# Common semaphore strides, fewer waits in the looped turns, and wait values set at the turn's top, in a gated delta-rule attention block with a mixture of experts

## The chip, the cores and the metric

One core of one Trainium2 chip. The time is device microseconds of the core, the median of several executions; the kernel before takes 1113.49 us (three runs, 1112.45 to 1115.27).

## The reference

One transformer layer on x of 4 x 256 tokens by 256 features, float32. The attention half is a linear attention with a delta rule: 16 heads, keys and values of 128, per token a decay and a write strength.

```python
h = _layernorm(x, axis=-1) * (1 + ca) + sa
q, k, v = (silu(causal_conv4(h @ W)) for W in (Wq, Wk, Wv))      # per head 128 wide
q, k = l2norm(q) * DK ** -0.5, l2norm(k)
def step(S, inp):
    qt, kt, vt, gt, bt = inp
    S = S * jnp.exp(gt)[..., None]
    err = jnp.einsum('bhk,bhkv->bhv', kt, S)
    delta = bt[..., None] * (vt - err)
    S = S + kt[..., None] * delta[:, :, None, :]
    return (S, jnp.einsum('bhk,bhkv->bhv', qt, S))
y = rmsnorm(o * silu(h @ Wg + bg)) * norm_w @ Wo
x = x + ga * y
x = x + gb * experts(_layernorm(x) * (1 + cb) + sb)              # 32 experts, top 8
```

## The kernel before

The attention is done in 32 units; a unit is one head for half of the tokens (512). The step over time is replaced by triangular systems over blocks of tokens that grow by doubling, in eight levels. Five engines each run their own program, and semaphores join them.

A unit goes through three stages that last one turn each, so every turn works on three units at once, and TensorE also begins a fourth. In the code `c` is the oldest unit, `b` the middle one, `a` the newest and `n` the one after. TensorE's program `body(c, b, a, n)` is an order written out by hand. It interleaves:

- for unit `b`: `products` (levels 1 to 7: keys by keys and queries, both scaled with the decays), `mult_1` and `mult_2` (the doubling of an inverse, with copies by ScalarE and VectorE between them), `turn_values`, and at the end `solve(b, 0)`;
- for unit `c`: `explain` and `solve` in alternation, `project_g`, `outputs`, `norm_columns`, `out_rows`;
- for unit `a`: `project_q`, `project_v`, `key_columns`, `own_keys`, `query_columns`, `products(a, 0)`; and for `n` last of all `project_k`.

TensorE's turns -3 to -1 and the last three are unrolled, and 29 turns run in a hardware loop over `j` (`pe.Fori`). VectorE, ScalarE and GpSimd loop in the same way over 30 turns (`pipeline`), SyncE over 29.

Each producer has a semaphore. `hsem(name, per)` gives it the number of steps that it counts in a unit (1, 2, 3, 4, 5, 6, 8, or 16 for a transfer). A wait for step k of unit u is for `nth(s, u, k)`: in an unrolled turn a constant, in a looped one `j * per + constant`, a value that the engine's queue must work out in a register before the wait. The queue also works out addresses that depend on `j`: `project` reads the half of the tokens that the unit stands for. `passed()` puts an increment of a semaphore that nobody waits for behind the waits of a step, so that they stand on an instruction of the queue, and not on the first matmul.

SyncE's queue loads in a written order: taps and weights of the four units and the eight decay tables of each unit (256 KB each). At its top, `load_cg(b)` waits for `s_sg`, ScalarE's gate of unit c, which follows `project_g`. The fourth decay load behind it is `load_decay(a, 1)`, `s_dec[1]`, and VectorE waits for that one at `scale(a, 1)` (L901), ahead of `fir_v`, `add_rows`, and the next turn's `norms`, `own_key` and `pick(b, 0)`, whose result TensorE wants at `mult_1(b, 0)`.

After the 32 units follow the sum with x, the second layer norm, the routing and the experts, which the change leaves alone.

Of the kernel before, what the change touches and what calls it, by code (L numbers as in the profile page):

```python
# [51 lines left out]
def build(nc, d, out):  # L52
    ctx = ExitStack()
    with ctx:
# [95 lines left out]
        PER = {}  # L150

        def hsem(name, per):
            s = sem(name)
            PER[id(s)] = per
            return s

# [23 lines left out]
        def nth(s, u, k, back=0):  # L180

            n = (u[1] - back + (id(s) in PRIMED)) * PER[id(s)] + k
            return max(n, 0) if u[0] is None else u[0] * PER[id(s)] + n

        with ExitStack() as heads:
# [28 lines left out]


            s_wk, s_wq, s_wv, s_wg = hsem("s_wk", 16), hsem("s_wq", 16), hsem("s_wv", 16), hsem("s_wg", 16)
            s_ck, s_cq, s_cv, s_cg = hsem("s_ck", 16), hsem("s_cq", 16), hsem("s_cv", 16), hsem("s_cg", 16)
            s_wo = hsem("s_wo", 16)
            s_dec = [hsem(f"s_dec{lv}", 16) for lv in range(LEVELS)]
# [9 lines left out]
            s_M, s_inv, s_inv5, s_dl = hsem("s_M", 5), hsem("s_inv", 1), hsem("s_inv5", 1), hsem("s_dl", 4)  # L229
# [3 lines left out]
            s_fk, s_fq, s_fv, s_scaled = hsem("s_fk", 3), hsem("s_fq", 3), hsem("s_fv", 3), hsem("s_scaled", 8)  # L233
            s_ev, s_sse, s_c, s_X, s_XT = hsem("s_ev", 6), hsem("s_sse", 1), hsem("s_c", 3), hsem("s_X", 6), hsem("s_XT", 5)
            s_x0, s_take, s_z, s_qn = hsem("s_x0", 1), hsem("s_take", 3), hsem("s_z", 1), hsem("s_qn", 2)
# [59 lines left out]
            with nc.Block() as block:  # L295
                @block.sync
                def _(sp):
# [43 lines left out]
                    def load_wk(u):  # L341
                        sp.wait_ge(s_pk, nth(s_pk, u, 1, 1))
                        weights(u, 0, s_wk)

                    def load_wq(u):
                        sp.wait_ge(s_pq, nth(s_pq, u, 1, 1))
                        weights(u, 1, s_wq)
# [44 lines left out]
                    load_wk(at(None, 1))  # L392
                    load_wq(at(None, 1))
# [9 lines left out]
                    def body(c, b, a, n, late=False):  # L403
# [5 lines left out]
                        if n:  # L409
                            load_ck(n)  # L410
                            if not (n[0] is None and n[1] == 1):
                                load_wk(n)
# [5 lines left out]
                        if n:  # L418
                            if not (n[0] is None and n[1] == 1):
                                load_wq(n)  # L420
# [37 lines left out]
                def _(pool):  # L458
# [13 lines left out]
                    def scale(u, lv):  # L472

                        pool.wait_ge(s_Q, nth(s_Q, u, 1))
                        pool.wait_ge(s_dec[lv], nth(s_dec[lv], u, 16))
# [48 lines left out]
                def _(act):  # L524
# [26 lines left out]
                    def tap_k(a):  # L551
                        act.wait_ge(s_ck, nth(s_ck, a, 16))
# [3 lines left out]
                    def tap_q(a):  # L556
                        act.wait_ge(s_cq, nth(s_cq, a, 16))
# [3 lines left out]
                    def tap_v(a):  # L561
                        act.wait_ge(s_cv, nth(s_cv, a, 16))
# [42 lines left out]
                    def rows(c, k):  # L605
# [4 lines left out]
                        last.then_inc(s_dl, 1)  # L610
# [3 lines left out]
                    def half_step(b, lv):  # L614

                        act.wait_ge(s_m1, nth(s_m1, b, lv + 1))
                        act.copy(M1[:, :, :], pm).then_inc(s_M, 1)  # L617

                    def gate(c):
                        act.wait_ge(s_cg, nth(s_cg, c, 16))  # L620
# [3 lines left out]
                    def out_scale(c):  # L624
                        act.wait_ge(s_wo, nth(s_wo, c, 16))
# [21 lines left out]
                    def half_step_5(b):  # L647
# [4 lines left out]
                        last.then_inc(s_M, 1)  # L652
# [113 lines left out]
                def _(dve):  # L766
# [82 lines left out]
                    def fir(a, acc, ps, k, tapped, done):  # L849

                        o, p_ = (z.rearrange("p (b t) -> p b t", b=BU) for z in (acc, ps))
                        for sh in (1, 2, 3):
                            if sh == 1:
                                dve.wait_ge(tapped, nth(tapped, a, 1))
                            else:
                                dve.wait_ge(done, nth(done, a, sh - 1))
                            dve.scalar_tensor_tensor(o[:, :, sh:], p_[:, :, 0:T - sh], cw[:, 4 * k + 3 - sh:4 * k + 4 - sh],  # L857
                                                     o[:, :, sh:], ALU.mult, ALU.add).then_inc(done, 1)
# [10 lines left out]
                    def norms(b):  # L869
# [4 lines left out]
                        if not (b[0] is None and b[1] == 0):  # L874
                            dve.wait_ge(s_kn, nth(s_kn, b, 1, 1))
# [8 lines left out]
                                          ALU.mult).then_inc(s_X, 1)  # L884

                    def own_key(b):

                        dve.wait_ge(s_diag, nth(s_diag, b, 1))
                        if not (b[0] is None and b[1] == 0):
# [4 lines left out]
                                            bM2[:, 0:NU * 32].rearrange("p (n i) -> p n i", n=NU)).then_inc(s_ev, 1)  # L894
# [9 lines left out]
                    def pick(b, lv):  # L904
# [11 lines left out]
                        last.then_inc(s_ev, 1)  # L916
# [7 lines left out]
                    def grow(b, lv):  # L924
# [7 lines left out]
                        dve.tensor_tensor(X[:, :, :], X[:, :, :], m2, ALU.subtract).then_inc(s_X, 1)  # L932

                    def turn(b, lv):

                        dve.wait_ge(s_X, nth(s_X, b, lv + 2))
                        if lv == 0 and not (b[0] is None and b[1] == 0):
                            dve.wait_ge(s_inv, nth(s_inv, b, 1, 1))
                        dve.transpose(XT.rearrange("p n j -> p (n j)"), X.rearrange("p n j -> p (n j)"))\
                           .then_inc(s_XT, 1)  # L940

                    def take(c, k):
# [6 lines left out]
                           .then_inc(s_take, 1)  # L949

                    def gated_output(c):

                        dve.wait_ge(s_o, nth(s_o, c, 1))
                        dve.wait_ge(s_sg, nth(s_sg, c, 1))
# [110 lines left out]
                def _(pe):  # L1065
# [38 lines left out]

                    def passed():

# [3 lines left out]
                    def project(u, w, ps):  # L1110

                        t0 = half_of(u) * TU
                        for c in range(DC):
                            last = pe.matmul(ps, wh[:, w, c, :], hT[:, c, bass.ds(t0, TU)],  # L1114
                                             start=c == 0, stop=c == DC - 1)
                        return last

                    def project_k(a):
                        pe.wait_ge(s_wk, nth(s_wk, a, 16))
# [12 lines left out]
                    def project_v(a):  # L1132
                        pe.wait_ge(s_wv, nth(s_wv, a, 16))
                        pe.wait_ge(s_fk, nth(s_fk, a, 3))
# [607 lines left out]
```

## Time and profile before

| | |
|---|---|
| median of three runs | 1113.49 us |
| the profiled execution's own time | 1107.3 us |
| its span, from the first to the last instruction | 1105.5 us |
| TensorE busy | 994.0 us (90%) |
| VectorE busy | 839.1 us (76%) |
| ScalarE, GpSimd busy | 589.6 us (53%), 306.7 us (28%) |
| mean DMA rate | 108 GB/s |
| mean granted TensorE clock | 0.951 |

The profile counts as busy only what the engines compute. Instructions of the queues (waits, register arithmetic, branches) are no busy time; a query by line shows them, as `PEldq` for TensorE and `DVEq` for VectorE. The records of a float32 matmul of the program are several, each a weight load (`PEld`) and a multiplication (`PE`).

### The profile page before, as it was taken

What the parts mean: (1) busy time and instruction counts of PE and PEld (TensorE: products, weight loads), DVE (VectorE), ACT (ScalarE), POOL (GpSimd) and SP (SyncE); (2) the same over time, 40 slices, a digit from 0 to 9 for tenths busy, and PEclk for the clock granted to TensorE, in tenths of its full rate; (3) what the DMA queues carried; (4) which work ended last, traced back from release to release, by engine and by line L of the source; (5) the groups of instructions that cost most, each with busy time, mean ns of one, the idle gap of its engine ahead of it and who ended that gap; (6) DMA issues with size and microseconds to landing.
All of it is one profiled execution on the core that took longest, in us unless ns stands there. A gap on an engine that the chain in (4) does not pass through costs nothing. (4 is left out here: it accounts for less than half of the span.)

```text
span 1105.5 us, 60272 instructions
## 1 busy us (share of the span) xinstructions
PE 994.0 (90%) x23240; PEld 617.0 (56%) x23240; DVE 839.1 (76%) x2127; ACT 589.6 (53%) x1826; POOL 306.7 (28%) x368
## 2 busy tenths in 40 slices
PE   6347899999999999999999999999999884899997
PEld 5124566666666666666656566656666552544445
DVE  4877688888888888888888888878888744667772
ACT  1224366666666666666656566666666631333320
POOL 2021234433333333344333333333333410000000
PEclk9856899999999999999999999999999976899999
DMA  4043433333333333333333333433334320055551
GB/s 132 10 155 106 143 103 102 119 112 101 100 104 108 114 112 116 111 102 117 109 108 100 101 106 116 110 112 107 116 103 111 100 62 20 1 184 192 188 181 39
DMA packets 98067, 119.76 MB, mean 108 GB/s; under 512 B 26448, under 2 KB 58576, under 8 KB 98032
## 3 DMA queue, kind: packets, MB, share of 16 engines
q1 hardware_dynamic: 98032, 119.26, 35.7%
q8 instruction: 26, 0.43, 0.2%
q14 instruction: 9, 0.07, 0.0%
HBM read 113.85 MB, written 5.37 MB: 108 GB/s over the span
## 5 line engine op out<-in xcount | busy, mean ns | idle before, releaser
L1114 PE MATMUL pX<-hT,wh 128*128 (+1 forms) x512 | 262.6, 637 | 34.0 <-DVE Kr L857 15.7
L479 POOL TENSOR_TENSOR KQ<-dec,Q 128x256 f32<-128x256 f32 x256 | 203.4, 821 | 145.0 <-DMA dec<-decay_dram 70.6
L902 DVE TENSOR_TENSOR KQ<-dec,K 128x512 f32<-128x512 f32 x256 | 181.4, 719 | 26.0 <-issue 23.3
L1114 PEld LDWEIGHTS pX<-hT,wh 128*128 128x128 f32 x512 | 89.8, 195 | 115.9 <-issue 114.4
L609 ACT COPY dl<-pM 64x128 f32<-64x128 f32 x256 | 66.1, 258 | 105.4 <-PE pM L1272 99.8
L617 ACT COPY M<-pM 128x128 f32<-128x128 f32 x128 | 34.1, 266 | 146.3 <-PE pM L1235 144.7
L499 POOL TENSOR_TENSOR rms<-ms,halfs 128x4 f32<-128x4 f32 x32 | 32.2, 1008 | 227.0 <-DVE ms L970 227.0
L932 DVE TENSOR_TENSOR X<-X,pM 128x128 f32<-128x128 f32 x128 | 36.5, 285 | 74.8 <-PE pM L1253 74.8
L1235 PE MATMUL pM<-X,A 32*32 32x32 f32 x5120 | 74.5, 195 | 11.0 <-DVE Aq L915 5.4
L1235 PEld LDWEIGHTS pM<-X,A 32*32 32x32 f32 x5120 | 57.1, 108 | 48.6 <-issue 42.8
L494 POOL TENSOR_TENSOR rqs<-sse,halfs 128x4 f32<-128x4 f32 x32 | 32.2, 1007 | 181.0 <-DVE t L960 181.0
L1201 PEld LDWEIGHTS pW<-KQ 128*32 128x32 f32 x5120 | 58.7, 113 | 42.4 <-issue 38.6
L1201 PE MATMUL pW<-KQ 128*32 128x32 f32 x5120 | 74.3, 200 | 3.2 <-issue 2.0
L857 DVE SCALAR_TENSOR_TENSOR Kr<-pX,cw,Kr 128x510 f32<-128x510 f32 (+2 forms) x96 | 71.4, 743 | 7.5 <-ACT Kr L554 5.2
L857 DVE SCALAR_TENSOR_TENSOR Vr<-pX,cw,Vr 128x510 f32<-128x510 f32 (+2 forms) x96 | 71.4, 744 | 2.3
L857 DVE SCALAR_TENSOR_TENSOR Qr<-pX,cw,Qr 128x510 f32<-128x510 f32 (+2 forms) x96 | 71.4, 743 | 2.3
L1253 PEld LDWEIGHTS pM<-M,XT 32*32 32x32 f32 x4096 | 44.8, 107 | 44.9 <-issue 42.1
L1253 PE MATMUL pM<-M,XT 32*32 32x32 f32 x4096 | 59.3, 195 | 7.2 <-ACT M L617 4.9
L1599 DVE TENSOR_TENSOR hw<-rl,cwb 128x1024 f32<-128x1024 f32 x32 | 39.2, 1224 | 33.6 <-ACT rl L1510 33.5
L1272 PE MATMUL pM<-R,XC 64*64 64x128 f32 x512 | 57.5, 297 | 5.5 <-issue 1.8
L1664 PE MATMUL pM<-hw,w 128*128 128x512 f32 x128 | 60.2, 594 | 0.6 <-DVE hw L1601 0.6
L915 DVE COPY_PREDICATED A<-masks,pW 128x64 f32<-128x64 int32 x160 | 39.3, 246 | 20.8 <-PE pW L1201 11.6
(212 smaller groups left out, 1890.6 us busy)
## 6 DMA issues: line engine op xcount, KB each, us to landing
dec<-decay_dram SPq DMA_DIRECT2D x256, 256.0 KB
wh<-Wh_dram SPq DMA_DIRECT2D x128, 128.0 KB, 3.6
cwb<-route_dram SPq DMA_DIRECT2D x32, 512.0 KB, 3.9
wo<-Wo_dram SPq DMA_DIRECT2D x32, 128.0 KB, 5.6
w<-w_dram SPq DMA_DIRECT2D x64, 64.0 KB, 2.0
decay_dram<-lev SPq DMA_DIRECT2D x8, 256.0 KB, 4.5
decay_dram<-lev SPq DMA_DIRECT2D x1, 2048.0 KB, 9.0
lev<-wmod_dram SPq DMA_DIRECT2D x1, 1536.0 KB, 6.3
```

The costliest lines, as they stand in the source:

```text
L479: pool.tensor_tensor(later(KQ[:, lv, 1, :], s), later(dec[:, lv, :], s), later(Q[:, :], s), ALU.mult).then_inc(s_qscaled, 1)
L609: last = act.copy(dl[lane(p), 2 * (k // 2) + (p ^ k % 2), :], bC[lane(p), 0:P])
L857: dve.scalar_tensor_tensor(o[:, :, sh:], p_[:, :, 0:T - sh], cw[:, 4 * k + 3 - sh:4 * k + 4 - sh], o[:, :, sh:], ALU.mult, ALU.add).then_i ...
L902: dve.tensor_tensor(KQ[:, lv, 0, :], dec[:, lv, :], K[:, :], ALU.mult).then_inc(s_scaled, 1)
L915: last = dve.copy_predicated(to[k], m, ps[:, :, k, :, :])
L1114: last = pe.matmul(ps, wh[:, w, c, :], hT[:, c, bass.ds(t0, TU)], start=c == 0, stop=c == DC - 1)
L1201: last = pe.matmul(ps[32 * q:32 * q + 32, n * 32:(n + 1) * 32], kq[:, 0, t0:t0 + 32], mv_[:, :, m0:m0 + 16 // s, 1, :], start=True, stop=True)
L1235: last = pe.matmul(bM1[r, n * 32:(n + 1) * 32], A[r, lv, n, :], X[r, n, :], start=True, stop=True)
L1253: last = pe.matmul(bM2[r, c], XT[r, n, :], M1[r, n, :], start=True, stop=True)
L1272: last = pe.matmul(bC[r, 0:P], XC[r, k, :], R[r, k, :], start=True, stop=True)
L1599: dve.tensor_tensor(hw[k][:, :], rl[k][:, :], cwb[k][:, :], ALU.mult).then_inc(s_cm[k], 1)
L1664: last = pe.matmul(pY[hf][:, :], w2[k][:, :], hw[k][:, hf * HALF:(hf + 1) * HALF], start=False, stop=stop, skip_group_check=True)
```

## The change

`hsem(name, steps, per)` now has a stride of its own: semaphores with 3 to 6 steps in a unit count in strides of 8, as those with 8 steps do, and their last step adds what is left (`step_of`). So one register serves the same step of many semaphores. In looped turns (`looped(u)`) waits are left out that follow from other waits; the unrolled turns keep them. `products` loses its `passed()`. And TensorE's loop begins with `prepare(j)`, which works out the wait values and the addresses of the projections; where they are wanted later in the turn they are in registers.

```diff
+        SHARED = 8
+        STEPS, PER = {}, {}
+        def hsem(name, steps, per=None):
             s = sem(name)
-            PER[id(s)] = per
+            STEPS[id(s)], PER[id(s)] = steps, per or steps
             return s
+        def count(s, k):
+            return PER[id(s)] if k == STEPS[id(s)] else k
+        def step_of(s, k):
+            return count(s, k) - count(s, k - 1) if k > 1 else count(s, k)
         def nth(s, u, k, back=0):
-            n = (u[1] - back + (id(s) in PRIMED)) * PER[id(s)] + k
+            n = (u[1] - back + (id(s) in PRIMED)) * PER[id(s)] + count(s, k)
+        def looped(u):
+            return u[0] is not None
...
-            s_m1, s_m2, s_solve, s_explain = hsem("s_m1", 6), hsem("s_m2", 5), hsem("s_solve", 4), hsem("s_explain", 3)
+            s_m1, s_m2, s_solve, s_explain = hsem("s_m1", 6, SHARED), hsem("s_m2", 5, SHARED), hsem("s_solve", 4, SHARED), hsem("s_explain", 3, SHARED)
...
-                        act.copy(M1[:, :, :], pm).then_inc(s_M, 1)
+                        act.copy(M1[:, :, :], pm).then_inc(s_M, step_of(s_M, lv))
...
                     def own_key(b):
-                        dve.wait_ge(s_diag, nth(s_diag, b, 1))
+                        if not looped(b):
+                            dve.wait_ge(s_diag, nth(s_diag, b, 1))
...
                     def scale(u, lv):
-                        dve.wait_ge(s_K, nth(s_K, u, 1))
-                        dve.wait_ge(s_dec[lv], nth(s_dec[lv], u, 16))
-                        if not (u[0] is None and u[1] == 0):
+                        if lv == 0 or not looped(u):
+                            dve.wait_ge(s_K, nth(s_K, u, 1))
+                        dve.wait_ge(s_dec[lv], nth(s_dec[lv], u, 1))
+                        if not looped(u) and u[1] > 0:
                             dve.wait_ge(s_prod, nth(s_prod, u, lv + 1, 1))
...
+                    def columns_of(u, c):
+                        t0 = half_of(u) * TU if looped(u) else (u[1] >> 4) * TU
+                        return hT[:, c, bass.ds(t0, TU)]
+                    def prepare(j):
+                        for n in range(1, 2 * SHARED + 1):
+                            pe.to_reg(j * SHARED + n)
+                        for n in range(16, 80, 16):
+                            pe.to_reg(j * 16 + n)
+                        for n in range(1, 4):
+                            pe.to_reg(j + n)
+                        for off in (0, 2, 3):
+                            for c in range(DC):
+                                pe.lower_ap_or_imm(columns_of(at(j, off), c))
...
                     def project_q(a):
-                        pe.wait_ge(s_wq, nth(s_wq, a, 16))
+                        pe.wait_ge(s_wq, nth(s_wq, a, 1))
                         if not (a[0] is None and a[1] <= 1):
                             pe.wait_ge(s_sg, nth(s_sg, a, 1, 2))
-                        if not (a[0] is None and a[1] == 0):
+                        if not looped(a) and a[1] > 0:
                             pe.wait_ge(s_fq, nth(s_fq, a, 3, 1))
                     def project_v(a):
-                        pe.wait_ge(s_fk, nth(s_fk, a, 3))
+                        if not looped(a):
+                            pe.wait_ge(s_fk, nth(s_fk, a, 3))
                     def project_g(c):
-                        pe.wait_ge(s_acc1, nth(s_acc1, c, 1, 1))
+                        if not looped(c):
+                            pe.wait_ge(s_acc1, nth(s_acc1, c, 1, 1))
...
                     def products(b, lv):
-                        pe.wait_ge(s_scaled, nth(s_scaled, b, lv + 1))
+                        if lv == 3 or not looped(b):
+                            pe.wait_ge(s_scaled, nth(s_scaled, b, lv + 1))
                         pe.wait_ge(s_qscaled, nth(s_qscaled, b, lv + 1))
-                        if lv < 2:
-                            ...
-                        elif lv < 7:
-                            pe.wait_ge(s_ev, nth(s_ev, b, lv))
-                        else:
-                            pe.wait_ge(s_l5, nth(s_l5, b, 1))
-                        passed()
+                        if lv == 1 and looped(b):
+                            pe.wait_ge(s_l7, nth(s_l7, b, 1, 1))
+                        if not looped(b):
+                            ...
                     def mult_1(b, lv):
-                        pe.wait_ge(s_X, nth(s_X, b, lv + 1))
-                        if lv < SMALL:
+                        if lv > 0 or not looped(b):
+                            pe.wait_ge(s_X, nth(s_X, b, lv + 1))
+                        if lv == 0 or lv < SMALL and not looped(b):
                             pe.wait_ge(s_ev, nth(s_ev, b, lv + 2))
...
                     def solve(c, k):
-                            pe.wait_ge(s_inv5, nth(s_inv5, c, 1))
-                            pe.wait_ge(s_R, nth(s_R, c, 1))
+                            if not looped(c):
+                                pe.wait_ge(s_inv5, nth(s_inv5, c, 1))
+                                pe.wait_ge(s_R, nth(s_R, c, 1))
...
                     with pe.Fori(0, UNITS - 3) as j:
+                        prepare(j)
                         body(at(j, 0), at(j, 1), at(j, 2), at(j, 3))
```

The left-out parts do the same for the other semaphores, the other `then_inc` of a step in the middle, and the waits of `norms`, `gated_output`, `key_columns`, `mult_2`, `explain`, `outputs`, `turn_values` and `out_rows`. SyncE's waits stay as many as they were, and the two first loads of the weights ahead of its loop stay in the same place.

## Rows read from the trace of the kernel before

**Rows 1.** The page: span and busy times.
```profile
span 1105.5 us, 60272 instructions
PE 994.0 (90%) x23240; PEld 617.0 (56%) x23240; DVE 839.1 (76%) x2127; ACT 589.6 (53%) x1826; POOL 306.7 (28%) x368
```

**Rows 2.** Windows, width, then busy times, clock: 28 looped turns, the shortest, two neighbours.
```profile
143.70:855.34 711.64, 688.69 (x19825) 440.77 (x19825) 587.99 (x1591) 463.86 (x1540) 259.20 (x308) 1.00 0.37 109
143.70:168.84 25.14, 24.46 (x709) 15.67 (x709) 20.24 (x53) 16.50 (x55) 8.75 (x11) 1.00 0.38 104
549.45:574.65 25.20, 24.60 (x709) 15.72 (x709) 20.12 (x53) 16.25 (x56) 9.13 (x11) 1.00 0.38 103
574.65:600.40 25.75, 24.62 (x709) 15.72 (x709) 20.96 (x58) 16.58 (x57) 9.27 (x11) 1.00 0.36 108
```

**Rows 3.** Timeline of TensorE's matmuls in one turn: start, us, group, idle before.
```profile
501.50 0.43 PE L1289 MATMUL pM<-dl,A 64*64 64x128 f32 x4
502.01 1.98 PE L1114 MATMUL pX<-hT,wh 128*128 x4
504.71 0.91 PE L1201 MATMUL pW<-KQ 128*32 128x32 f32 x64
505.55 0.66 PE L1285 MATMUL pM<-dl,A 128*64 128x128 f32 x8
506.13 0.45 PE L1253 MATMUL pM<-M,XT 32*32 32x32 f32 x32
506.86 0.69 PE L1114 MATMUL pX<-hT,wh 128*128 x1 [0.27 <-issue]
...
510.11 0.45 PE L1253 MATMUL pM<-M,XT 32*32 32x32 f32 x32
510.49 0.44 PE L1289 MATMUL pM<-dl,A 64*64 64x128 f32 x4
510.86 0.46 PE L1201 MATMUL pW<-KQ 128*32 128x32 f32 x32
511.24 0.45 PE L1235 MATMUL pM<-X,A 32*32 32x32 f32 x32
...
523.29 0.46 PE L1201 MATMUL pW<-KQ 128*32 128x32 f32 x32
523.93 1.98 PE L1114 MATMUL pX<-hT,wh 128*128 x4 [0.19 <-issue]
525.84 0.46 PE L1201 MATMUL pW<-KQ 128*32 128x32 f32 x32
```

**Rows 4.** TensorE's queue ahead of the projection at 506.86, by line (ns min/median/max).
```profile
L1125 PEldq ALU_OP  x1: 32/32/32, 506.2 to 506.2; - x1
L1127 PEldq EVENT_SEMAPHORE  x1: 51/51/51, 506.3 to 506.3; - x1
L1129 PEldq ALU_OP  x1: 32/32/32, 506.4 to 506.4; - x1
L1114 PEldq FUSED_REGOPS  x3: 51/51/59, 506.5 to 506.9; - x3
L1114 PEldq ALU_OP  x1: 36/36/36, 506.7 to 506.7; - x1
```

**Rows 5.** TensorE's queue behind the loop's branch, in the shadow of the projection at 523.93.
```profile
L1405 PEldq FUSED_REGOPS  x1: 50/50/50, 524.4 to 524.4; - x1
```

**Rows 6.** Waits in 28 looped turns (total us, times, longest): VectorE; SyncE's queue.
```profile
DVE KQ L902 <- issue: 23.3, 24, 2.5
...
SPq L312 <- ACT SG L622: 167.7, 28, 6.6
```

**Rows 7.** One turn's transfers as SyncE issues them; VectorE's wait at L901 in it.
```profile
556.58 0.33 SPq L324 DMA_DIRECT2D cg<-cw_dram  x1
...
563.26 1.60 SPq L330 DMA_DIRECT2D dec<-decay_dram  x2
...
L901 DVEq EVENT_SEMAPHORE  x1: 1660/1660/1660, 567.7 to 567.7; - x1
```

More of the change, by code:

```diff
@@ L339, in taken, with load_wk, load_wq @@
                         sp.wait_ge(s_qscaled, nth(s_qscaled, u, lv + 1))
-                    def load_wk(u):
+                    def load_wk(u, ahead=False):
+                        if u[0] is None and u[1] == 1 and not ahead:
+                            return
                         sp.wait_ge(s_pk, nth(s_pk, u, 1, 1))
                         weights(u, 0, s_wk)
-                    def load_wq(u):
+                    def load_wq(u, ahead=False):
+                        if u[0] is None and u[1] == 1 and not ahead:
+                            return
                         sp.wait_ge(s_pq, nth(s_pq, u, 1, 1))
@@ L410, in body @@
                             load_ck(n)
-                            if not (n[0] is None and n[1] == 1):
-                                load_wk(n)
+                            load_wk(n)
                         if a:
@@ L418, in body @@
                         if n:
-                            if not (n[0] is None and n[1] == 1):
-                                load_wq(n)
+                            load_wq(n)
                         if a:
@@ L1155, in key_columns @@
                     def key_columns(a):
-                        pe.wait_ge(s_sqk, nth(s_sqk, a, 1))
+                        if not looped(a):
+                            pe.wait_ge(s_sqk, nth(s_sqk, a, 1))
                         if not (a[0] is None and a[1] == 0):
@@ L1240, in mult_1 @@
                                                      X[p0:p0 + 32, n, :], start=True, stop=True)
-                        last.then_inc(s_m1, 1)
+                        last.then_inc(s_m1, step_of(s_m1, lv + 1))
                     def mult_2(b, lv):
                         pe.wait_ge(s_M, nth(s_M, b, lv))
-                        pe.wait_ge(s_XT, nth(s_XT, b, lv))
+                        if lv > 1 or not looped(b):
+                            pe.wait_ge(s_XT, nth(s_XT, b, lv))
                         passed()
@@ L1265, in solve @@
                         else:
[L1266 to L1267 removed]
+                            if not looped(c):
+                                pe.wait_ge(s_inv5, nth(s_inv5, c, 1))
+                                pe.wait_ge(s_R, nth(s_R, c, 1))
                             pe.wait_ge(s_ms, nth(s_ms, c, 2, 1))
@@ L1290, in explain @@
                                                  dl[lane(b_), 2 * blk + b_, :], start=True, stop=True)
-                        last.then_inc(s_explain, 1)
+                        last.then_inc(s_explain, step_of(s_explain, k + 1))
                     def outputs(c):
-                        pe.wait_ge(s_wide, nth(s_wide, c, 1))
+                        if not looped(c):
+                            pe.wait_ge(s_wide, nth(s_wide, c, 1))
                         pe.wait_ge(s_dl, nth(s_dl, c, 4))
@@ L1306, in turn_values @@
                         pe.wait_ge(s_V, nth(s_V, b, 1))
-                        pe.wait_ge(s_acc0, nth(s_acc0, b, 1, 2))
+                        if not looped(b):
+                            pe.wait_ge(s_acc0, nth(s_acc0, b, 1, 2))
                         for slot in range(NU):
@@ L1320, in out_rows @@
                             pe.wait_ge(s_z, nth(s_z, c, 1))
-                            pe.wait_ge(s_won, nth(s_won, c, 1))
-                            if c[0] is not None or c[1] + 1 < UNITS:
+                            if not looped(c):
+                                pe.wait_ge(s_won, nth(s_won, c, 1))
+                            if not looped(c) and c[1] + 1 < UNITS:
                                 pe.wait_ge(s_R, nth(s_R, c, 1, -1))
```

91 lines of the change are left out of this document (47 added, 44 removed).

## The prediction

> **What bounds the kernel now.** I read the page first. TensorE is busy for 90% of the span, the other engines for 76% and less [rows 1]. The chain of waits that the page prints runs through the experts alone and says nothing of the part that changes, so I went on by windows. Of the 1105.5 us, 28 looped turns take 711.64, or 25.42 us each, at a granted clock of 1.00, the full 2.4 GHz; the shortest takes 25.14 [rows 2]. TensorE counts as busy for 24.6 us of a turn and VectorE for 21.0 (587.99 / 28). So TensorE sets the turn, and the question is what lies between its matmuls, which a busy time whose ends are modelled does not tell.
>
> The timeline does, read by starts. The same kind of group takes different times until the next one starts. A `mult_2` (L1253, 32 records) is followed after 0.38 us at 510.11, but after 0.73 us at 506.13, where `project_q` comes next. An `explain` (L1289) takes 0.37 us at 510.49, and 0.51 us at 501.50 ahead of `project_g`. A `products` (L1201) takes 0.38 us at 510.86, and 0.64 us at 523.29 ahead of `project_k` [rows 3]. The long ones stand ahead of projections, where the queue has the most to do. Queried by line, the stretch ahead of 506.86 shows five register instructions and one wait from 506.2 on; the third of the fused ones, at 506.9, is the second address, behind the first load [rows 4]. That is six in 0.6 us, thus 0.10 us each, though they last only 32 to 59 ns. Elsewhere a group has one or two of them in front, and they hide: an instruction of the queue runs as soon as the group before is handed over, while the array still works on that.
>
> **The gain on TensorE.** Per looped turn, each priced as the long distance less the short one [rows 3]:
> - `project_q`: 0.73 - 0.38 = 0.35 us. Its values and both addresses are then in registers, one of three waits is gone.
> - `project_k`: 0.64 - 0.38 = 0.26; a wait of two semaphores stays, so 0.24.
> - `project_g`: 0.51 - 0.37 = 0.14; one wait stays and can ride on the first load.
> - `products` 2 and 3 stand back to back, 64 records in 0.84 us (504.71 to 505.55), where 2 x 0.38 = 0.76 would do: 0.08. Here the queue has a sum and two waits between groups of one shape, and keeps one or none.
> - `solve(b, 0)`: three queue instructions become two, one at 0.10 [rows 4]. `products(b, 6)`: three become none; I take 0.03.
>
> Sum 0.94 us. All other edits on TensorE (a wait less ahead of `mult_1`, `mult_2`, `explain`, `outputs`) I cost at nothing: the 0.37 and 0.38 us of [rows 3] already have a sum and one or two waits in them, so the matmuls of the group before hide these. If that cover were gone, they would give 0.1 each, some ten in a turn; that they give nothing is the lower bound. No dropped wait can stall anything, as the awaited thing is implied by a later one.
>
> **The price: the block at the turn's top.** `prepare` sets 16 + 4 + 3 values and six addresses. One fused instruction does several steps: behind the branch a single one of 50 ns stands for the copy of j, the product j x 8 and a sum [rows 5]. From 32-36 ns for one step and 50 for three I take 8 ns a step, and 0.06 us until the next instruction. The values are 25 steps; in fives that is 5 or 6 instructions of 0.13 us, 0.7. The addresses now take twelve instructions in a turn, four each for three projections (those ahead of 506.86 are one such set); shifts and masks may not fuse, so I leave ten, 1.0 us. Block: 1.7 us. Bounds: 1.4, if all packs tightly; 5.0, if each of about 50 steps stands alone at 0.10.
>
> What covers it is `project_k`: it starts at 523.93 and the next group at 525.84, 1.91 us [rows 3]. The queue is past branch and fused instruction at 524.4 + 0.05, 0.55 us in [rows 5]. After the change it no longer has address work there, and reaches the branch some 0.27 us sooner (two instructions ahead of the first load that the array no longer waits for, and one behind it). Then two waits of `products(b, 1)` take 0.2. Free: 1.91 - 0.28 - 0.20 = 1.43 us. So 1.7 - 1.43 = 0.27 us show; I take 0.25, with 0 and 3.5 as ends.
>
> **What is late next: a decay table.** VectorE waits in 24 of 28 looped turns, 23.3 us in all and up to 2.5, before L902, put down to "issue" [rows 6]; by line it is the wait at L901, 1.66 us long at 567.7 [rows 7], that is `scale(a, 1)` for the transfer of `s_dec[1]`. SyncE's queue stands 6 us a turn at its first load until `s_sg` comes (167.7 / 28 [rows 6]), then issues: 556.58 the first, 563.26 the decay of level 1, 6.7 us later [rows 7], and the wait ends at 567.7 + 1.7 = 569.4. TensorE forgives about as much as that: the turn with this wait took 25.20 us, but the one behind it 25.75 [rows 2], since `pick(b, 0)` then came late for `mult_1(b, 0)`. This is where the 25.42 - 25.14 = 0.28 us of a mean turn go today. After the change TensorE's need for `pick(b, 0)` moves up by 0.94 - 0.25 a turn. The transfer moves up only by what is gained ahead of `s_sg` (0.14, less the block) and by two or three register instructions of SyncE at 0.08 that the common strides save. VectorE saves about 0.05 by its shorter wait. So VectorE is later by some 0.35 us against TensorE, in a turn that is at the edge about every second time: half of it shows, 0.17 us. Ends: 0, and 0.6, if every turn becomes bound by that chain.
>
> **Sum.** 0.94 - 0.25 - 0.17 = 0.52 us a turn, times 29 looped turns 15.1 us. The six unrolled turns lose `passed()` in `products`, below 0.5 us together; the experts are untouched. The profiled execution had a span of 1105.5 and took 1107.3 us itself; 1107.3 - 15.3 = 1092.0. The median shown is 6.2 above it, so the same sum gives 1098.
>
> **A rule against it.** The groups after which the next starts 0.73, 0.64 and 0.51 us later [rows 3] show a queue that is not ahead of the array. The Trainium skill, "Advanced Engine Details and Errata", section "Sequencer and Instruction Queues", has engine instructions read and queued while control work goes on, and a depth of 64 for TensorE; a queue that deep would be far ahead, register work would cost nothing, and the time would stay 1113. This case's rows disagree for six queue instructions in a row, and agree for one or two.
>
> **The rivals.**
> - *All of it arrives* (0.15): the block hides wholly and the decay table does not bite, 0.94 x 29 = 27 us, 1086. For it: 1.4 us would fit in 1.43. Against: VectorE's wait stands in 24 turns of 28.
> - *The decay chain takes the place* (0.15): the turns are bound by `s_sg`, SyncE, the transfer, VectorE. They then gain only what this chain gains, 0.15 to 0.3 us, 4 to 9 us, 1107. For it: the wait of up to 2.5 us and the 25.75 turn. Against: the shortest turns bear a wait too.
> - *Nothing* (0.10): register work is merely moved from one bare place to another, 0.94 of gain against 0.94 of block or stalls; or the gaps ahead of projections are the array's own. 1113. Against the latter: the queue works until right before the first load [rows 4].
> - *Slower* (0.10): the block doesn't pack. At 0.10 us a step, 50 steps are 5.0 us, of which 3.5 are bare: 0.94 - 3.5 = -2.6 us a turn, 75 us, 1188. It decides from a block of 1.43 + 0.94 = 2.4 us on, some 24 instructions. For it: three of the five register instructions ahead of 506.86 are not fused [rows 4]. Against: waits, a shift or a mask stand between those, and the values of the block have none between them.
> - *The forecast* (0.50): 0.25 to 0.7 us a turn, 7 to 20 us.
>
> **How the numbers follow.** The likeliest is 1098; its own range is 1093 to 1106. Toward the others I go down to 1086, the whole gain, and up to 1110, which takes in the decay chain and part of "nothing"; out of it remain most of "nothing" and "slower". 0.3% is 3.3 us, about what a measurement of this kernel can tell. Faster: 0.50 + 0.15 + 0.15 less a little = 0.79; same 0.11; slower 0.10.
>
> **What the profile after should show.** By starts: the group ahead of `project_q` takes 0.38 us and not 0.73, that ahead of `project_k` 0.40, that ahead of `project_g` 0.37. Behind the branch stand 13 to 17 register instructions in a row; the distance from `project_k` to `products(b, 1)` grows from 1.91 to 2.1 or 2.2 us. The shortest turn takes 24.4 to 24.6 us, the mean 24.9. VectorE's wait at L901's counterpart grows from 0.8 us a turn to over 1. The forecast is wrong if the block takes more than 2.4 us, if `project_k`'s shadow ends earlier than I count, or if turns no longer differ, because one chain outside TensorE sets them all.

## The result, and the profile of the changed kernel

The changed kernel takes 1080.4 us, the median of four executions (1077.3 to 1086.1), against 1113.3 (1112.5 to 1115.3) before: a ratio of 0.971, interval 0.967 to 0.975. A later set of six executions of the same program gave 1090.3 (1084.7 to 1094.9) against 1113.8, 0.979 (0.975 to 0.983). The first profiled execution took 1079.8 us. Ratios leave disturbed executions out, the medians below do not, so one or two of them differ a little. The forecast was 1098, with 1086 to 1110: right in sign, too slow, and the first result lies below the range; the later one lies inside it.

The page of the changed kernel, its span and busy times, beside [rows 1]:

```profile
span 1077.9 us, 58183 instructions
...
PE 979.4 (91%) x23240; PEld 609.4 (57%) x23240; DVE 839.3 (78%) x2127; ACT 588.6 (55%) x1826; POOL 306.3 (28%) x368
```

Every engine does the same work; 2089 instructions are gone, all of queues. The windows of the changed kernel, as in [rows 2] (28 looped turns, one of the shortest turns, one of the long ones):

```profile
143.60:834.08 690.48, 676.87 (x19835) 437.05 (x19824) 587.42 (x1591) 462.70 (x1539) 258.83 (x308) 1.00 0.38 112
218.97:243.00 24.03, 24.03 (x720) 15.54 (x708) 20.50 (x57) 16.39 (x55) 9.27 (x11) 1.00 0.40 111
538.46:563.82 25.36, 24.27 (x721) 15.62 (x708) 21.19 (x59) 16.39 (x56) 9.26 (x11) 1.00 0.38 110
```

The 28 turns gained 21.2 us (0.76 each), the part behind them 6.4 (250.2 to 243.8), the part ahead 0.1: 27.6 us of span. The shortest turn went from 25.14 to 24.03, so 1.11 us; the mean, 24.66, stands 0.63 above the shortest, where it stood 0.28 above before. More was won on TensorE than forecast, and more of it was lost to waits.

TensorE's matmuls of the shortest turn, the lines that answer to [rows 3]:

```profile
218.60 0.46 PE L1241 MATMUL pW<-KQ 128*32 128x32 f32 x32
218.99 1.98 PE L1149 MATMUL pX<-hT,wh 128*128 x4
220.91 0.46 PE L1241 MATMUL pW<-KQ 128*32 128x32 f32 x32
...
221.68 0.44 PE L1333 MATMUL pM<-dl,A 64*64 64x128 f32 x4
222.05 1.98 PE L1149 MATMUL pX<-hT,wh 128*128 x4
...
224.71 0.76 PE L1241 MATMUL pW<-KQ 128*32 128x32 f32 x64
225.40 0.66 PE L1329 MATMUL pM<-dl,A 128*64 128x128 f32 x8
225.99 0.45 PE L1295 MATMUL pM<-M,XT 32*32 32x32 f32 x32
226.37 1.98 PE L1149 MATMUL pX<-hT,wh 128*128 x4
```

Read by starts: ahead of `project_k` 0.39 us (was 0.64), of `project_g` 0.37 (0.51), of `project_q` 0.38 (0.73), the pair of `products` 0.69 (0.84). And `project_k` is followed after 1.92 us (1.91 before): the block at the top costs nothing. TensorE's queue behind one branch, by line:

```profile
L1452 PEldq COMPARE_BRANCH  x1: 213/213/213, 513.7 to 513.7; - x1
L1452 PEldq FUSED_REGOPS  x1: 68/68/68, 513.9 to 513.9; - x1
...
L1133 PEldq FUSED_REGOPS  x2: 69/72/74, 514.1 to 514.2; - x2
...
L1135 PEldq FUSED_REGOPS  x1: 96/96/96, 514.4 to 514.4; - x1
...
L1140 PEldq ALU_OP  x5: 36/36/36, 514.5 to 515.2; - x5
L1140 PEldq FUSED_REGOPS  x3: 74/74/79, 514.6 to 515.3; - x3
...
L1223 PEldq EVENT_SEMAPHORE  x1: 51/51/51, 515.4 to 515.4; - x1
```

Eleven instructions in 1.3 us. Twenty-three wait values are three of them, the six addresses eight. The queue is through at 515.46; the first load of `products(b, 1)` starts at 515.61.

Two lines of the waits in the looped turns answer to [rows 6]. The wait for the decay table now rides on VectorE's instruction, and so is put down to the transfer. It is 0.96 us a turn, where [rows 6] had 0.83. The second line is TensorE's wait ahead of `mult_1`:

```profile
DVE KQ L921 <- DMA dec<-decay_dram: 26.9, 27, 1.9
...
PE pM L1276 <- DVE Aq L934: 10.0, 19, 0.7
```

The first of these waits is for `load_decay(a, 1)`, the third decay load behind `load_cg(b)` and not the fourth: the order is 4, 3, 1.

### The profile page after: what moved, and what is told of

Same layout as the page of the kernel before. It is cut to its first block and busy times, and to the rows that moved or that the text cites. A ratio compares the mean times of both kernels' runs of the same rounds, so it can differ in the third digit from the quotient of the medians.

```text
span 1077.9 us, 58183 instructions
## 1 busy us (share of the span) xinstructions
PE 979.4 (91%) x23240; PEld 609.4 (57%) x23240; DVE 839.3 (78%) x2127; ACT 588.6 (55%) x1826; POOL 306.3 (28%) x368
## 5 line engine op out<-in xcount | busy, mean ns | idle before, releaser
L921 DVE TENSOR_TENSOR KQ<-dec,K 128x512 f32<-128x512 f32 x256 | 184.6, 731 | 29.1 <-DMA dec<-decay_dram 29.1
L1241 PEld LDWEIGHTS pW<-KQ 128*32 128x32 f32 x5120 | 55.4, 112 | 40.6 <-issue 36.2
L1241 PE MATMUL pW<-KQ 128*32 128x32 f32 x5120 | 70.0, 200 | 3.0 <-issue 1.2
L958 DVE STREAM_TRANSPOSE XT<-X 128x128 f32<-128x128 f32 x160 | 49.1, 307 | 2.3
```

The source lines that it names most:

```text
L921: dve.tensor_tensor(KQ[:, lv, 0, :], dec[:, lv, :], K[:, :], ALU.mult).then_inc(s_scaled, 1)
L1241: last = pe.matmul(ps[32 * q:32 * q + 32, n * 32:(n + 1) * 32], kq[:, 0, t0:t0 + 32], mv_[:, :, m0:m0 + 16 // s, 1, :], start=True, stop=True)
```

## The experiments

For each profiled execution: the 28 looped turns, their mean, the shortest, and what comes behind them. Each ratio is to the executions of the kernel before in the same set, whose medians lie between 1108.2 and 1115.0 us.

| kernel | median us | ratio (95%) | 28 turns | mean | shortest | behind |
|---|---|---|---|---|---|---|
| before | 1113.3 | | 711.6 | 25.42 | 25.14 | 250.2 |
| after | 1080.4 | 0.971 (0.967-0.975) | 690.5 | 24.66 | 24.03 | 243.8 |
| after, second set | 1090.3 | 0.979 (0.975-0.983) | 695.4 | 24.83 | 24.03 | 244.9 |
| no `prepare` | 1092.6 | 0.981 (0.974-0.987) | 699.9 | 25.00 | 24.63 | 245.9 |
| looped waits kept | 1093.5 | 0.973 (0.963-0.983) | 697.9 | 24.93 | 24.14 | 245.8 |
| strides only | 1112.7 | 0.998 (0.992-1.004) | 708.7 | 25.31 | 25.03 | 256.7 |
| `passed()` back | 1086.3 | 0.978 (0.970-0.987) | 695.2 | 24.83 | 24.03 | 242.9 |
| 12 increments more | 1134.0 | 1.016 (1.010-1.022) | 738.3 | 26.37 | 25.64 | 249.7 |
| decay 1 ahead of 4 | 1138.2 | 1.023 (1.013-1.034) | 744.4 | 26.59 | 24.58 | 251.4 |
| the same in before | 1152.4 | 1.036 (1.027-1.044) | 758.8 | 27.10 | 25.67 | 248.8 |
| decay 1 at the top | 1075.3 | 0.965 (0.961-0.969) | 682.1 | 24.36 | 24.07 | 253.9 |
| the same in before | 1109.5 | 0.995 (0.991-0.999) | 705.7 | 25.20 | 25.15 | 254.4 |
| decay 1 and taps at the top | 1065.5 | 0.955 (0.950-0.961) | 672.6 | 24.02 | 23.99 | 247.0 |
| 16 increments ahead of all | 1091.4 | 0.980 (0.975-0.986) | 694.5 | 24.80 | 24.14 | 244.7 |

### The parts of the change

**Without `prepare`.**

```diff
                     with pe.Fori(0, UNITS - 3) as j:
-                        prepare(j)
                         body(at(j, 0), at(j, 1), at(j, 2), at(j, 3))
```

> The changed kernel without the block at the turn's top: strides and dropped waits stay, values and addresses are worked out where they are used again. Theory Q (the gain is register work of TensorE's queue that moved from bare places into the shadow of project_k): the distances ahead of project_q, project_k and project_g grow again by 0.2 to 0.35, 0.1 to 0.2 and 0.1 us, the shortest turn goes from 24.03 to 24.5 or 24.7 us, the time to 1090 to 1097 us. Rival W (the gain is the waits that are gone, and the block is indifferent): shortest turn below 24.2 us, time within 4 us of 1080.

The shortest turn is 0.60 us longer, the mean 0.17 to 0.34. By starts (medians over the turns), the distance ahead of `project_q` is 0.63 us here and 0.38 with `prepare`, ahead of `project_k` 0.62 and 0.39, ahead of `project_g` 0.41 and 0.37. In the shortest turn `prepare` is worth what it removes; in the mean turn half of it or more is lost again.

**All looped waits kept**, strides and `prepare` as in the change (each `if not looped(...)` ahead of a wait made true).

> The changed kernel with every wait of before kept in the looped turns of all engines; strides, block at the top and products without passed() stay. Theory Q: no address work ahead of the projections, so most of the gain stays; two waits more ahead of products(b, 1) outlast the shadow of project_k by 0.1, the pairs of products lose 0.1 to 0.2, shortest turn 24.2 to 24.5 us, time 1084 to 1092 us. Rival W: nearly all of the gain is lost, 1100 us or more.

The shortest turn is 0.11 longer: with the values in registers a wait costs TensorE little. The median lies 3 us above that of the second set, and the spread is wide (1076.8 to 1095.2), so the median decides nothing finer.

**Strides only**: waits kept, `passed()` back, no `prepare`.

> Common strides alone: every wait of before, no block at the top, passed() back in products. Theory Q: fewer values to work out, but those that lie bare ahead of the projections are mostly addresses, so little changes: shortest turn 24.9 to 25.14 us, time 1104 to 1113 us. Rival (the shared registers themselves are the gain): below 1095 us.

0.998, no difference that can be told; the shortest turn gains 0.11. Of the shortest turn's 1.11 us the common strides alone give 0.11, the dropped waits with the dropped `passed()` 0.40 more, and `prepare` on top 0.60.

**`passed()` back in `products`**, all else as in the change.

> The changed kernel with passed() back in products, in looped and unrolled turns. Theory Q: a wait that stood on the first weight load stands on an instruction of the queue again; hidden wherever shapes change, bare between products 2 and 3 (0.05 to 0.1 us), shortest turn 24.03 to 24.2 us, time 1080 to 1086 us.

The shortest turn stays at 24.03, and the median lies between the two sets of the changed kernel. `passed()` costs nothing that can be told.

**Twelve more instructions at the turn's top.**

```diff
                         prepare(j)
+                        for _ in range(12):
+                            pe.sem_inc(s_passed, 1)
```

> The changed kernel with twelve increments of an idle semaphore on TensorE's queue right behind the block at the turn's top. In the trace of the changed kernel the queue is ready only 0.1 us before project_k ends. Theory Q: at 0.06 to 0.1 us each they add 0.6 to 1.1 us to the distance from project_k to products(b, 1), of which up to 0.4 is taken back at the wait ahead of mult_1(b, 0); time 1080 + 29 x 0.3 to 0.7, 1089 to 1101 us. Rival (the queue is far ahead of the array): no change, 1080 us.

TensorE's matmuls in this kernel: `project_k` and what follows it.

```profile
536.59 1.98 PE L1149 MATMUL pX<-hT,wh 128*128 x4
540.15 0.46 PE L1241 MATMUL pW<-KQ 128*32 128x32 f32 x32 [1.58 <-POOL KQ L495]
```

3.56 us where it was 1.92: 1.64 us bare here, and much the same in every turn (3.52 to 3.69 us); the shortest and mean turns are 1.61 and 1.71 longer. I had expected 0.6 to 1.1 us, part of it taken back at `mult_1(b, 0)`, and 1089 to 1101 us in all; nothing of it came back. The trace names GpSimd as the releaser, since a wait for it stands last in the queue; but the increments occupy the queue until the very end. The queue ends 1.79 us behind the branch in the changed kernel and 3.53 here, 0.145 us for each increment (which lasts 51 ns). Some 0.1 us of `project_k`'s shadow was left over. So the block of the change ends just inside it, and another instruction costs 0.1 us or more in each turn: the rival "slower", which decides from some 24 instructions, had the mechanism right; the block has 11, and with 12 more the kernel is slower than before.

### Where the mean turn's excess comes from

**The table of level 1 loaded ahead of levels 4 and 3**, in the changed kernel and in the one before.

```diff
                         if a:
+                            load_decay(a, 1)
                             load_decay(a, 4)
                             load_decay(a, 3)
...
                             load_cv(a)
-                            load_decay(a, 1)
```

> The changed kernel with SyncE's load of the decay table of level 1 ahead of those of levels 4 and 3 (first of the decays in its turn, some 3 us sooner). Theory D (the 0.63 us that a mean turn is above the shortest come from VectorE's wait for that table and then TensorE's wait ahead of mult_1(b, 0)): VectorE's wait falls from 27 us to near 0, the mean turn comes to 24.1 to 24.3 us, time 1080 - 10 to 16, 1064 to 1070 us. Rival (another chain, or the transfers are late whatever the order): within 4 us of 1080.

> The kernel before with the same move of the level 1 load. Theory D: at most the 0.28 us that its mean turn is above its shortest come back, 29 x 0.28 = 8 us, 1105 us. If the prediction's term for the decay table were a cost of the change alone, nothing comes, 1113 us.

Both are slower than without the move, by 4 to 5% and by 3.6%, against what I expected. Two waits in the looped turns of the changed kernel with the move:

```profile
ACT Vr L580 <- DMA cw<-cw_dram: 63.4, 26, 3.8
...
DVE A L934 <- PE pW L1241: 38.4, 34, 3.1
```

VectorE's wait for the table is gone. The second line is VectorE waiting for TensorE's `products`, now late (1.0 us in the changed kernel). And ScalarE now waits for `s_cv`, the taps of the values: 63.4 us, where the changed kernel shows

```profile
ACT Vr L580 <- DMA cw<-cw_dram: 15.0, 17, 1.9
```

The taps are 2 KB. Issued behind two tables and three weight matrices (896 KB) they land 4.6 us after their issue in the changed kernel, and 5.5 us with the third table ahead of them; those of keys and queries, ahead of the tables, take 1.6. On SyncE the taps' issue also comes 1.0 us later behind the turn's first load (7.0 us, was 6.0). So how long a transfer takes to land depends on what was issued ahead of it. The Trainium skill, "DMA: Bandwidth & Descriptors", section "Queues, rings and completion order", has each DMA engine consume the descriptors of a ring in ring order; the taps' landing agrees. That the taps are what costs the 4 to 5% is read from the waits; no run moved them in this order alone.

**The same table at the very top of the turn**, ahead of the wait for `s_sg`, in both kernels.

```diff
                     def body(c, b, a, n, late=False):
+                        if a:
+                            load_decay(a, 1)
                         if b:
                             load_cg(b)
...
                             load_cv(a)
-                            load_decay(a, 1)
```

> The kernel after, with the load of the level-1 decay table as the first thing of SyncE's turn, ahead of its wait for s_sg. The table is free there: both engines have read the old one by the end of the turn before. Theory D (what the mean turn has above the shortest, 0.63 us, is the chain s_sg, SyncE, five tables one behind the other, VectorE): VectorE's wait for the table (26.9 us in 28 turns) is gone, the tables behind it are shorter by one, mean turn 24.2 to 24.45 us, shortest 24.0, median 1068 to 1075 us. Theory R (the written order is tight everywhere; moving this table ahead of level 4 and 3 behind s_sg cost 52 us, and here too the wait only goes to another transfer): mean turn 24.7 or more, median 1080 to 1100.

> The same move in the kernel before, where the mean turn is only 0.28 us above the shortest. Theory D: mean turn 25.42 to 25.2, median 3 to 8 us below the kernel before. Theory R: not faster. If this gains as much as the move in the kernel after, the change did not bring the table nearer to the edge, and my account of the 0.17 us was wrong in kind.

Now VectorE's wait for the table is gone, and TensorE's ahead of `mult_1` with it. The mean turn is 24.36, 0.29 above the shortest, and the median 1075.3 us. What is left above the shortest stands elsewhere: the wait of TensorE's `products` for GpSimd's scaled queries, 0.3 us in 2 turns in the changed kernel, is here

```profile
PEld pW L1242 <- POOL KQ L496: 12.9, 17, 0.8
```

In the kernel before the mean falls from 25.42 to 25.20, 0.05 above the shortest, and the ratio is 0.995. So the table cost 0.2 us a turn before and 0.3 to 0.5 after the change.

**The taps of the values too**, behind those of the queries.

```diff
                             load_cq(a)
+                            load_cv(a)
...
-                            load_cv(a)
```

> As the one with the table at the turn's top, and the taps of the values (2 KB) loaded behind those of the queries instead of behind two tables and two weights. Theory: a 2 KB transfer issued behind the tables lands 4.6 us later, one issued ahead of them 1.6 us later; ScalarE's wait for the taps (15.0 us in 17 turns) goes. If ScalarE's wait mattered for the turn, 1 to 4 us below the one with the table alone; if not, the same.

Windows of this kernel, the 28 turns and one of them:

```profile
139.24:811.81 672.57, 672.57 (x19835) 435.05 (x19824) 587.77 (x1594) 465.72 (x1538) 258.71 (x308) 1.00 0.39 115
643.70:667.69 23.99, 23.99 (x717) 15.53 (x708) 20.96 (x59) 16.63 (x56) 9.25 (x11) 1.00 0.39 116
```

Every turn takes 23.99 to 24.05, TensorE counts as busy for all of the 672.57 us, and its wait for GpSimd is gone. 1065.5 us (1056.6 to 1069.6), ratio 0.955: the version that beats both kernels, by two loads moved in SyncE's order. It gained 10 us on the table alone, more than the 1 to 4 I gave it. The whole excess of the mean turn, 0.63 to 0.80 us in the changed kernel, was these two transfers.

### Outside the loop

The part behind the loop became 6.4 us shorter, with hardly an edit in it. In the 14 profiles it takes 242.9 to 256.7 us, so it is a term of its own: with the table at the top it is 10 us longer than in the changed kernel (253.9, at a mean granted clock of 0.89, against 0.92), which eats part of what the loop gains there. Until the last `out_rows` starts, the three unrolled turns take 74.7 us before and 67.0 after; the experts 175.5 and 176.8. TensorE's matmuls of the kernel before, the lines with a pause put down to "issue" in the middle of a group and the part of the group ahead:

```profile
870.92 0.38 PE L1235 MATMUL pM<-X,A 32*32 32x32 f32 x20
872.66 0.31 PE L1235 MATMUL pM<-X,A 32*32 32x32 f32 x12 [1.36 <-issue]
...
881.19 0.32 PE L1201 MATMUL pW<-KQ 128*32 128x32 f32 x13
883.53 0.77 PE L1201 MATMUL pW<-KQ 128*32 128x32 f32 x51 [2.02 <-issue]
...
891.92 0.34 PE L1235 MATMUL pM<-X,A 32*32 32x32 f32 x18 [0.51 <-DVE X L932]
893.65 0.32 PE L1235 MATMUL pM<-X,A 32*32 32x32 f32 x14 [1.39 <-issue]
```

A fourth of 1.64 us follows at 899.44. No wait and no register work stands there, and none of the 28 looped turns has such a pause. The changed kernel has two:

```profile
859.41 0.32 PE L1241 MATMUL pW<-KQ 128*32 128x32 f32 x13 [0.77 <-ACT AqT L719]
860.38 0.38 PE L1241 MATMUL pW<-KQ 128*32 128x32 f32 x19 [0.65 <-issue]
...
870.51 0.32 PE L1295 MATMUL pM<-M,XT 32*32 32x32 f32 x15
872.06 0.33 PE L1295 MATMUL pM<-M,XT 32*32 32x32 f32 x17 [1.23 <-issue]
```

**Sixteen increments at the start of TensorE's program**, where it waits anyway: only the place of the later code changes.

```diff
+                    for _ in range(16):
+                        pe.sem_inc(s_passed, 1)
                     pe.wait_ge(s_gx, 1)
```

> The kernel after with 16 increments of a semaphore that nobody waits for at the start of TensorE's program, in time in which it waits anyway: all later code lies 16 instructions further on. Theory F (the idle time of 0.8 to 3.5 us in the middle of TensorE's groups, found only in the unrolled turns, comes of where the code lies): the loop stays as it is (28 turns 690 us, shortest 24.0), the idle stretches of the last three turns stand at other matmuls, and the part behind the loop moves by some us either way; median 1075 to 1088. Theory C (they are chance of one execution, or belong to fixed instructions): they stand at the same matmuls, or nowhere.

TensorE's matmuls of this kernel at the same two groups:

```profile
864.20 0.26 PE L1241 MATMUL pW<-KQ 128*32 128x32 f32 x5 [0.78 <-ACT AqT L719]
865.34 0.44 PE L1241 MATMUL pW<-KQ 128*32 128x32 f32 x27 [0.88 <-issue]
...
875.48 0.26 PE L1295 MATMUL pM<-M,XT 32*32 32x32 f32 x7
877.00 0.18 PE L1295 MATMUL pM<-M,XT 32*32 32x32 f32 x1 [1.26 <-issue]
```

The pause stands behind the 5th matmul of the group and not the 13th, and behind the 7th and not the 15th. Eight matmuls, each with its load, are 16 instructions: the pause belongs to a place in the code, and moved back by as many instructions as I had put in front. The median is 1091.4, outside the 1075 to 1088 that I expected.

**The changed kernel once more.**

> The changed kernel itself once more, on another chip or at another time, with a second profile. If the 16 instructions of padding in the run before cost anything (1091 us there), this one comes at 1077 to 1084 us. If chip or hour decide that, it may come at up to 1095. Theory F: the pauses in the unrolled turns stand behind the same matmul as in the first profile (the 13th of a products group, the 15th of a mult_2 group). Theory C: elsewhere. The mean looped turn of the first profile, 24.66 us, should return within 0.15 us if it is a property of the kernel.

The lines behind the pauses, of this second profile:

```profile
870.94 0.38 PE L1241 MATMUL pW<-KQ 128*32 128x32 f32 x19 [0.66 <-issue]
...
882.34 0.33 PE L1295 MATMUL pM<-M,XT 32*32 32x32 f32 x17 [0.95 <-issue]
```

The same matmuls, 19 and 17 left of 32. So chance does not choose the places, and my "below 0.5 us" for the unrolled turns is out. It does have a part in the lengths. Ahead of the loop the first profile has the first two of these lines, the second profile the other two, at the same matmuls:

```profile
99.97 0.32 PE L1295 MATMUL pM<-M,XT 32*32 32x32 f32 x13 [0.73 <-issue]
143.25 0.45 PE L1241 MATMUL pW<-KQ 128*32 128x32 f32 x28 [0.54 <-issue]
...
102.93 0.32 PE L1295 MATMUL pM<-M,XT 32*32 32x32 f32 x13 [2.57 <-issue]
148.12 0.45 PE L1241 MATMUL pW<-KQ 128*32 128x32 f32 x28 [2.45 <-issue]
```

Of the 10.8 us of span between the two profiles 4.9 lie in the loop, 4.9 ahead of it (143.6 to 148.5) and 1.0 behind. Ahead of it, TensorE's pauses put down to "issue" from 98 us on sum to 5.4 us in the first and 10.8 in the second, which is the whole difference there. The mean looped turn came back 0.17 us longer (within 0.15 expected): VectorE's wait for the table is 32.4 us and not 26.9, ScalarE's for the taps 21.1 and not 15.0; why these transfers came later is open. The 16 increments are not needed for a time of 1091.

**What TensorE waits for in the pauses** can be seen in the DMA view, which lists a kind of queue that it calls `instruction`. The first line is the page's, the same in both kernels, the second of the changed kernel's looped turns; the kernel before has none of these packets in its looped turns:

```profile
q8 instruction: 26, 0.43, 0.2%
...
q8 instruction: 1, 0.02, 0.0%
```

Each of these packets is 16 KB. Twelve of them start between 860.5 and 951.3 us of the kernel before, while TensorE goes through 2747 instructions, one for every 250, and each other engine through less than 200. And TensorE's pauses end a fixed time behind the landing of one:

| kernel | packet starts, takes | landed | TensorE goes on | later by |
|---|---|---|---|---|
| before | 869.79, 1.54 | 871.33 | 872.66 | 1.33 |
| before | 880.73, 1.33 | 882.06 | 883.53 | 1.47 |
| before | 890.90, 1.17 | 892.08 | 893.65 | 1.58 |
| before | 897.18, 0.95 | 898.13 | 899.44 | 1.31 |
| after | 857.97, 0.94 | 858.92 | 860.38 | 1.47 |
| after | 869.64, 0.94 | 870.58 | 872.06 | 1.48 |

In the 14 profiles 90 pauses of over 0.4 us stand in the middle of a group, none of them in a looped turn. Every one ends 1.1 to 1.6 us behind the landing of such a packet, and on either side of the loop they are multiples of 256 of TensorE's instructions apart. So the pauses are, by all that the traces show, TensorE waiting for its own code; no run changed how that is loaded. Why one packet comes late and the next in time is open, and so is why the places with a pause changed between the two kernels. Of the 7.7 us that the last three turns became shorter, 4.5 are pauses (6.4 before, 1.9 after); the rest goes with the granted clock, whose mean over them is 0.83 before and 0.89 after.

## Why the prediction was wrong

By its own sum the profiled execution should have gained 15.3 us (0.52 x 29 is 15.1; the forecast took off 15.3 and doesn't say where the 0.2 come from); it gained 27.5, and in the second set 16.8. Three terms failed: the block's cost, the part outside the loop put at next to nothing, and the offset of the median. Two more were too small, the gain on TensorE (0.94 us a turn for 1.11) and the loss to the decay table (0.17 for 0.35); in the first set they cancel. By steps, in us a looped turn:

| step | predicted | measured |
|---|---|---|
| `project_q`, `project_k`, `project_g` | 0.35, 0.24, 0.14 | 0.38, 0.22, 0.15 |
| pair of `products` | 0.08 | 0.14 |
| `solve(b, 0)`, `products(b, 6)` | 0.10, 0.03 | 0.16, 0.04 |
| other edits | 0 | 0.06 at two groups; -0.04 in small differences |
| gain on TensorE | 0.94 | 1.11 |
| block at the top, bare | 0.25 | 0 |
| decay table and what hangs on it | 0.17 more | 0.35 and 0.52 more |
| net | 0.52 | 0.76 and 0.59 |
| unrolled turns and all behind, in all | < 0.5 | 6.4 and 5.3 |

- **The places of the gain** were read rightly: long distance less short one gave the three projections within 0.03 us. Two short groups were undersized by 0.06 each. For the pair of `products` I took 2 x 0.38 us as the floor, and it takes 0.69. `solve(b, 0)` I priced by one instruction at 0.10 us; in the run with twelve increments more each took 0.145.
- **The block** was the step that failed in the loop: 0.25 us a turn were to show, and none did. I took 16 instructions and 1.7 us; it has 11 in 1.3. The method (so many instructions by the distance of two) was right at 0.12 us each, the packing of steps into them was not: I took five or six for the wait values, it needed three. With 1.43 us of free shadow the block vanished. The rival "all arrives" had said that.
- **The decay chain** was named rightly and undersized by half. I reasoned that VectorE is late by 0.35 us and that half of it shows. But TensorE's need moved up by the full 1.11, and a second transfer of the same burst, the taps, was late too; I had left it out. [rows 6, 7] showed the wait for the table alone; with it removed, ScalarE's wait for the taps grew from 15.0 to 24.0 us, and moving them gained 10 us.
- **The unrolled turns** I took as untouched, by their edits. The part behind the loop came 6.4 us shorter, the last three turns 7.7 (74.7 to 67.0), mostly by pauses in which TensorE waits for its code. That this was a gain is luck: no view of the kernel before could say which way it would go, and with the strides alone the part is 6.5 us longer than before. It did show them, and I read only looped turns.
- **The offset** of 6.2 us between the profiled execution and the median did not carry over: the changed kernel's profiled execution, 1079.8, is level with its median, 1080.4. The forecast for the profiled execution was 1092.0. The offset accounts for a third of the 18 us by which I missed the first median, the part behind the loop for another third, the loop for the rest.
- **The rule of a queue of 64**: the Trainium skill, "Advanced Engine Details and Errata", section "Sequencer and Instruction Queues", gives the depth; that register work would then be free and the change worth nothing was my working from it. The run without `prepare` and the one with twelve more increments disagree: queue work is free for as long as the group before lasts, and bare beyond it.

Of the rivals, "nothing" and "slower" fell. "All arrives" gave 1086 and the loop's TensorE part behaved so, but "the decay chain" held too: both at once, with 1.11 won and 0.35 to 0.52 given back. The second set, at 1090.3, lies within the range given; that does not mend the steps.

## What to carry to other kernels

Price register work and waits by the distance between the starts of two equal groups, and hide them behind the longest group: they are free until its shadow ends, here within 0.1 us, and cost 0.12 to 0.15 us each after that. When the bound engine becomes faster, look for every transfer of the same burst that it will now meet, not for the one that shows a wait: two loads moved out of a burst gave 15 to 25 us on top of the change's 23 to 33. Read unrolled code apart from looped code, with the packets of its `instruction` queue beside the pauses, and don't extend a single profile by its distance to the median.

## What the runs showed of the hardware

- TensorE pauses at fixed places in straight-line code, in the middle of groups, and not in looped turns: 90 pauses of 0.4 to 4.5 us in 14 profiles. In the kernel before 512, 512 and 256 instructions lie between one pause and the next (249 loads with 249 matmuls and 14 others; 124, 124 and 8); in the changed kernel 768. Each pause ends 1.1 to 1.6 us after a 16 KB packet of the `instruction` queue has landed; such packets come one for about 250 of TensorE's instructions in unrolled turns, and at most one in 28 looped turns of the two kernels. How long the pause at one place is changes from execution to execution (0.73 and 2.57 us).
- Behind such pauses the granted clock may fall: 1.00 over 855.3 to 883.5 before, 0.55 at 884.6 to 887.0 and 0.50 at 895.3 to 905.0, thus the lower level of 1.2 GHz; pauses of 2.02 and 1.64 us stood ahead of or in these stretches.
- A semaphore's increment may be larger than 1 on a compute instruction, at no cost that the busy times show: 839.1 us before and 839.3 after for VectorE, 589.6 and 588.6 for ScalarE.
- A 2 KB transfer issued behind 896 KB took 4.6 us to land; ahead of it, 1.6.
